# Attention stage: row factors of the LayerNorm turned by VectorE and stored in 128-byte pieces, two buffers; batch 3's V and the last maxima moved

### Which function is being tuned?

```python
def _layernorm(x, axis=-1, eps=1e-05):
    return (x - mean(x)) / sqrt(var(x) + eps)
# x (4, 2048, 512), ctx (4, 77, 512), f32; 16 heads of 32
Q, K, V = split(_layernorm(x) @ Wq.T), split(ctx @ Wq.T), split(ctx @ Wq.T)
x = x + softmax(Q @ K.T / sqrt(32)) @ V @ Wo.T
# then x + FFN(_layernorm(x)): 1408 inner columns, weights and activations
# fake-quantised to int8 codes, silu(gate) * up
```

### Which lines change?

The factors of a block are written into four columns of a [128, 32] tile, which VectorE transposes in squares of 32, and each of the four squares is stored as 4 rows of 128 bytes. The statistics of tiles 8 to 63 are taken 11 slots ahead and not 9, those of tiles 0 to 7 still 9 ahead; so slots -3 and -2 take two tiles each. The store is issued the slot after the factors are computed, and the broadcast load the slot after that. The variances and the broadcast row have two buffers, and the ring of x tiles four. The scales of the down weights go to DRAM in the same way, once. V of batch 3 is projected in slot 1 and not -2 (V of batch 2 stays in -3). In slot 60, the maxima matmuls of the last item come behind the output projection of that slot. TensorE's wait for the copies of V moves behind the scores. The factors of block 1 are copied ahead of the wait for the query projection.

```diff
-RINGS, RINGX = 2, 4
+RINGS, RINGX = 4, 4
+SQ = 32
-        rsb = sb("a_rsb", [P, TOK])
+        rsb = sb("a_rsb", [P, 2, TOK])
-        rs = sb("a_rs", [P, TT])
+        rs = sb("a_rs", [P, SQ])
+        rsT = sb("a_rsT", [P, SQ])
+        def measured_at(k):
+            ns = [k + 9, k + 11]
+            return [Item(n) for n, lo, hi in ((ns[0], 0, 2 * TT), (ns[1], 2 * TT, STEPS)) if lo <= n < hi]
...
 # SyncE
-                    if k % 4 == 2 and (n := at(k, 6)) and n.block > 1:
+                    if k % 4 == 1 and (n := at(k, 7)) and n.block > 1:
                         sp.wait_ge(rs_rdy, n.block + 1)
-                        for t in range(TT):
-                            sp.dma_start(rs_d[n.block, t], rs[:, t:t + 1]).then_inc(rs_out, 16)
-                    if k % 4 == 3 and (n := at(k, 5)) and n.block > 1:
-                        sp.wait_ge(rs_out, 16 * TT * (n.block - 1))
-                        sp.wait_ge(q_scaled, n.n)
-                        sp.dma_start(rsb[:], rs_d[n.block].rearrange("t p a -> a (t p)").to_broadcast([P, TOK])).then_inc(rsb_in, 16)
+                        for q in range(0, P, SQ):
+                            sp.dma_start(rs_d[n.block, :, q:q + SQ], rsT[q:q + TT]).then_inc(rs_out, 16)
+                    if k % 4 == 2 and (n := at(k, 6)) and n.block > 1:
+                        sp.wait_ge(rs_out, 16 * (P // SQ) * (n.block - 1))
+                        sp.wait_ge(q_scaled, n.n - TT)
+                        sp.dma_start(rsb[:, n.par], rs_d[n.block:n.block + 1].rearrange("b t p -> b (t p)").to_broadcast([P, TOK])
+                                     ).then_inc(rsb_in[n.par], 16)
...
 # VectorE, when the last tile of a block has been measured
-                        nc.vector.tensor_tensor(rs[:], rt[:], r0[:], ALU.mult).then_inc(rs_rdy, 1)
+                        if n.block < 2:
+                            nc.vector.tensor_tensor(rs[:, 0:TT], rt[:], r0[:], ALU.mult).then_inc(rs_rdy, 1)
+                        else:
+                            own.step(nc.vector.tensor_tensor(rs[:, 0:TT], rt[:], r0[:], ALU.mult))
+                            nc.vector.transpose(rsT[:], rs[:]).then_inc(rs_rdy, 1)
...
 # TensorE (the copy of V on ScalarE alike)
-                    if (n := at(k, 3)):
-                        ... maxima of item k + 3
-                    if (n := at(k, -7)):
-                        ... output projection of item k - 7
-                    if 2 <= k + 5 < BATCH:
-                        project_v(k + 5)
+                    if at(k, 4):
+                        maximum(at(k, 3))
+                    project(at(k, -7))
+                    if not at(k, 4):
+                        maximum(at(k, 3))
+                    if k == -3:
+                        project_v(2)
+                    if k == 1:
+                        project_v(3)
```

More of the change, by code:

```diff
@@ L106, in xattn_ffn @@
     dn_d = dram("dn_d", [KT, P, INNER], BF16)
-    dsc_d = dram("dsc_d", [KT, P, 1], F32)
-    rs_d = dram("rs_d", [BLOCKS, TT, P, 1], F32)
+    dsc_d = dram("dsc_d", [KT, P], F32)
+    rs_d = dram("rs_d", [BLOCKS, TT, P], F32)
     x_t = x.rearrange("b (n p t) d -> (b n) t p d", t=TT, p=P)
@@ L188 @@
 WCODES = 2 * IT + DCH * KT
+WROWS = 2 * IT + KT
 GU_CHUNKS = ((0, 4), (4, 8), (8, IT))
@@ L241, in attend @@
         dmax = sb("w_dmax", [P, DCH])
-        dsc = sb("w_dsc", [P, KT])
+        dsc = sb("w_dsc", [P, SQ])
+        dscT = sb("w_dscT", [P, SQ])
         bst = sb("a_bst", [P, 2, 6])
         bst1 = sb("a_bst1", [P, 6])
-        mv = sb("a_mv", [P, TT, 2])
+        mv = sb("a_mv", [P, 2, TT, 2])
         hold = sb("a_hold", [P, 1])
@@ L261, in attend @@
         wq_in = [sem(f"a_wq_in{n}") for n in range(2)]
+        rsb_in = [sem(f"a_rsb_in{n}") for n in range(2)]
         w_raw_in = [sem(f"w_raw_in{r}") for r in range(2)]
@@ L264, in attend @@
         w_out = [sem(f"w_out{r}") for r in range(2)]
-        ds_out = sem("w_ds_out")
+        ds_out, ds_turned = sem("w_ds_out"), sem("w_ds_turned")
         cx_in, id_in, mask_in, clip_in, p_hi, p_lo, k_done, k_hi, k_lo, kbd_rdy, v_done, v_rdy, esig_rdy = (sem("p_" + n) for n in (
@@ L268, in attend @@
         w_measured, w_scaled, w_coded, w_cast = (sem("w_" + n) for n in ("measured", "scaled", "coded", "cast"))
-        (w_in, c_in, cx_lo, wo_hi, wo_lo, consts, mx_zero, statted, r0_rdy, rs_rdy, rs_out, rsb_in, r_turned, rsb_rdy,
+        (w_in, c_in, cx_lo, wo_hi, wo_lo, consts, mx_zero, statted, r0_rdy, rs_rdy, rs_out, r_turned, rsb_rdy,
          xT_h, xT_l, q_done, q_scaled, qT_h, qT_l, scored, m_scored, maxed, m_turned, mT_rdy, exped,
@@ L272, in attend @@
          wc_hi, wc_lo, own_d, own_a) = (sem("a_" + n) for n in (
-             "w_in", "c_in", "cx_lo", "wo_hi", "wo_lo", "consts", "mx_zero", "statted", "r0_rdy", "rs_rdy", "rs_out", "rsb_in", "r_turned", "rsb_rdy",
+             "w_in", "c_in", "cx_lo", "wo_hi", "wo_lo", "consts", "mx_zero", "statted", "r0_rdy", "rs_rdy", "rs_out", "r_turned", "rsb_rdy",
              "xT_h", "xT_l", "q_done", "q_scaled", "qT_h", "qT_l", "scored", "m_scored", "maxed", "m_turned", "mT_rdy", "exped",
@@ L284, in at, with xs_turn, block_measured @@
             return Item(k + lag) if 0 <= k + lag < STEPS else None
+        def measured_at(k):
+            ns = [k + 9, k + 11]
+            return [Item(n) for n, lo, hi in ((ns[0], 0, 2 * TT), (ns[1], 2 * TT, STEPS)) if lo <= n < hi]
+        turn_of = {n.n: i for i, n in enumerate(n for k in SLOTS for n in measured_at(k))}
+        def xs_turn(n):
+            return turn_of[n.n] - TT
+        def block_measured(b):
+            return 1 + max(turn_of[TT * b + g] for g in range(TT))
         def projection(n):
@@ L353, in _ @@
                         sp.dma_start(x1_d[n.block, :, n.g], xr[:, n.g]).then_inc(x1_out[n.g], 16)
-                    if (n := at(k, 10)) and n.block > 0:
-                        after(sp, statted, n.n - RINGS + 1)
-                        sp.dma_start(xs[:, n.n % RINGS], x_t[n.block, n.g]).then_inc(xs_in[n.n % RINGS], 16)
+                    for n in measured_at(k + 1):
+                        if n.block > 0:
+                            m = xs_turn(n)
+                            if m >= RINGS:
+                                sp.wait_ge(statted, TT + m - RINGS + 1)
+                            sp.dma_start(xs[:, m % RINGS], x_t[n.block, n.g]).then_inc(xs_in[m % RINGS], 16)
                     if (n := at(k, 11)) and n.n >= RINGX:
@@ L365, in _ @@
                         load_weight(w)
[L366 to L372, removed]
+                    if k == W_FIRST + WSTEPS + 6:
+                        sp.wait_ge(ds_turned, 1)
+                        for q in range(0, P, SQ):
+                            sp.dma_start(dsc_d[:, q:q + SQ], dscT[q:q + KT]).then_inc(ds_out, 16)
+                    if k == W_FIRST + WSTEPS + 8:
+                        sp.wait_ge(ds_out, 16 * (P // SQ))
+                        sp.dma_start(dscale[:], dsc_d.rearrange("(o r) p -> o (r p)", o=1).to_broadcast([P, D])).then_inc(ds_in, 16)
                         for r in range(2):
                             sp.wait_ge(w_out[r], 16 * (WCODES // 2))
+                    if k % 4 == 1 and (n := at(k, 7)) and n.block > 1:
+                        sp.wait_ge(rs_rdy, n.block + 1)
+                        for q in range(0, P, SQ):
+                            sp.dma_start(rs_d[n.block, :, q:q + SQ], rsT[q:q + TT]).then_inc(rs_out, 16)
                     if k % 4 == 2 and (n := at(k, 6)) and n.block > 1:
-                        sp.wait_ge(rs_rdy, n.block + 1)
-                        for t in range(TT):
-                            sp.dma_start(rs_d[n.block, t], rs[:, t:t + 1]).then_inc(rs_out, 16)
-                    if k % 4 == 3 and (n := at(k, 5)) and n.block > 1:
-                        sp.wait_ge(rs_out, 16 * TT * (n.block - 1))
-                        sp.wait_ge(q_scaled, n.n)
-                        sp.dma_start(rsb[:], rs_d[n.block].rearrange("t p a -> a (t p)").to_broadcast([P, TOK])).then_inc(rsb_in, 16)
+                        sp.wait_ge(rs_out, 16 * (P // SQ) * (n.block - 1))
+                        sp.wait_ge(q_scaled, n.n - TT)
+                        sp.dma_start(rsb[:, n.par], rs_d[n.block:n.block + 1].rearrange("b t p -> b (t p)").to_broadcast([P, TOK])
+                                     ).then_inc(rsb_in[n.par], 16)
                     c = k - (STEPS - 4)
@@ L461, in root @@
                 def root(b):
-                    act.wait_ge(statted, TT * (b + 1))
-                    nc.scalar.activation(lnv[:], mv[:, :, 1], ACT.Ln, bias=epsb[:, 0:1]).then_inc(own_a, 1)
+                    act.wait_ge(statted, block_measured(b))
+                    nc.scalar.activation(lnv[:], mv[:, b % 2, :, 1], ACT.Ln, bias=epsb[:, 0:1]).then_inc(own_a, 1)
                     act.wait_ge(own_a, b + 1)
@@ L497, in _ @@
                         nc.scalar.activation(xT[:, n.par, 0, n.g], xt32[:, n.n % RINGX], ACT.Copy).then_inc(xT_h, 1)
```

(91 more changed lines are left out.)

### What did one profiled run look like?

One profiled execution on the slowest core, in us unless ns is written; L12 is line 12 of the kernel. 1 busy time (PEld: TensorE's weight loads), 2 busy tenths in 40 slices (PEclk: granted clock), 3 DMA queues, 4 the chain that ended last, 5 costly groups with the idle time before them and its releaser, 6 DMA issues. The chain is left out here.

```text
span 1136.4 us, 17267 instructions
## 1 busy us (share of the span) xinstructions
PE 1101.0 (97%) x6173; PEld 621.7 (55%) x6203; DVE 794.3 (70%) x1394; ACT 621.2 (55%) x765; POOL 385.9 (34%) x317
## 2 busy tenths in 40 slices
PE   9888999999999999999999999999999999999988
PEld 7645665666666666666664644444444444444433
DVE  6646776777767666766654667777777777786667
ACT  4355555555555555555545366666666664865340
POOL 6555444454444454444321100000000000275655
PEclk9989999999999999999999999999999999999999
DMA  7345889779957686867338537676767522899995
GB/s 246 103 93 43 193 199 163 128 192 196 178 113 182 170 176 114 176 175 141 57 56 231 192 107 255 217 255 213 259 213 259 176 57 93 331 412 426 427 416 217
DMA packets 130773, 223.00 MB, mean 196 GB/s; under 512 B 67328, under 2 KB 76160, under 8 KB 118784
## 3 DMA queue, kind: packets, MB, share of 16 engines
q1 hardware_dynamic: 130688, 221.90, 68.2%
HBM read 137.15 MB, written 72.51 MB: 185 GB/s over the span
## 5 line engine op out<-in xcount | busy, mean ns | idle before, releaser
L732 PE MATMUL a_Q<-a_xT,wq 128*128 128x512 f32 x768 | 198.2, 408 | 1.9 <-DVE a_q L613 1.9
L902 ACT ACTIVATE e_sg<-e_G,x_gus 128x512 f32<-128x512 f32 x176 | 119.2, 686 | 114.5 <-PE e_G L995 110.0
L958 DVE SCALAR_TENSOR_TENSOR h<-e_U,x_gus,e_sg 128x512 f32<-128x512 f32 x176 | 131.9, 749 | 70.1 <-PE e_U L999 42.6
L420 POOL TENSOR_TENSOR a_aT<-a_att,a_aT 128x512 fp32r<-128x512 f32 x64 | 82.7, 1292 | 287.9 <-ACT a_aT L493 287.9
L999 PE MATMUL e_U<-e_cT,gu 128*128 128x512 bf16 x690 | 178.8, 379 | 0.7
L995 PE MATMUL e_G<-e_cT,gu 128*128 128x512 bf16 x690 | 178.8, 379 | 0.7
L1105 POOL TENSOR_TENSOR x<-x,c_y 128x512 f32<-128x512 f32 x32 | 51.7, 1648 | 365.3 <-DVE c_y L1134 354.9
L767 PE MATMUL a_O<-a_wo,a_aT 128*128 128x512 f32 x720 | 175.3, 392 | 0.0
L732 PEld LDWEIGHTS a_Q<-a_xT,wq 128*128 128x128 f32 x768 | 143.2, 193 | 55.5 <-issue 26.8
L1178 PE MATMUL c_Y<-dn,gu 128*128 128x512 bf16 x660 | 143.8, 379 | 5.4 <-DVE gu L1127 5.4
L767 PEld LDWEIGHTS a_O<-a_wo,a_aT 128*128 128x128 f32 x720 | 132.2, 188 | 27.6 <-issue 2.5
(11 more groups left out here) (137 smaller groups left out, 1343.6 us busy)
## 6 DMA issues: line engine op xcount, KB each, us to landing
x<-x_d SPq DMA_DIRECT2D x24, 1024.0 KB, 6.3
h_d<-h SPq DMA_DIRECT2D x24, 1024.0 KB, 4.1
h<-h_d SPq DMA_DIRECT2D x11, 1536.0 KB, 17.3
a_xr<-in_x SPq DMA_DIRECT2D x64, 256.0 KB, 4.4
a_xt<-in_xT SPq DMA_DIRECT2D x64, 256.0 KB, 5.5
x_d<-a_xr SPq DMA_DIRECT2D x64, 256.0 KB, 3.7
a_xs<-in_x SPq DMA_DIRECT2D x60, 256.0 KB, 5.3
h<-h_d SPq DMA_DIRECT2D x11, 1280.0 KB, 19.9
```

Of the source, the lines that this page charges most:

```text
L420: nc.gpsimd.tensor_tensor(aT[:, n.par, 1, n.g], att[:], aT[:, n.par, 0, n.g].bitcast(F32), ALU.subtract).then_inc(aT_l, 1)
L732: mm = nc.tensor.matmul(Q[:], wq[:, wp, j, P * n.g:P * (n.g + 1)], xT[:, n.par, xp, j], start=(ins == 0), stop=(ins == 3 * KT - 1))
L902: nc.scalar.activation(sg[:, s], G[:, t % GU], ACT.Silu, scale=gus[:, t:t + 1]).then_inc(silued, 1)
L958: nc.vector.scalar_tensor_tensor(out=h[:, place(u, p), t], in0=U[:, t % GU], scalar=gus[:, IT + t:IT + t + 1], in1=sg[:, s], op0=ALU.mult, ...
```

### What were the times without the change?

| | |
|---|---|
| median of 3 runs | 1135.25 us (1135.02 to 1139.03) |
| the profiled execution | 1138.15 us, span 1136.4 us |
| TensorE busy, whole span | 1101.0 us (97%) |
| VectorE, ScalarE, GpSimd busy | 794.3, 621.2, 385.9 us |
| TensorE busy in 220 to 600 us | 100%, save 0.03 us |
| TensorE's mean granted clock | 0.991 of full speed |
| one projection of V (12 matmuls) on TensorE | 2.9 us |
| loads of the broadcast factors | 14, 5.4 us each to landing (4.5 to 8.7) |
| SyncE's queue waiting for the factors (L379), 20 to 240 us | 33.3 us, 5 times |
| SyncE's queue waiting for their stores (L384), 20 to 240 us | 24.1 us, 5 times |

### What did the forecast say?

TensorE was taken to bound the attention stage. Terms of 7.9, 5.0, 5.0 and 3.9 us sum to 21.8 us; less 4.8 us, 1135.2 - 17.0 gives about 1118 us, range 1110 to 1129.

### What happened to the run time?

The kernel now needs 1.5% less time.

| | before | changed |
|---|---|---|
| median | 1135.97 us (1135.02 to 1139.03, 4 runs) | 1118.75 us (1118.54 to 1118.99, 4 runs) |
| ratio to before | | 0.9848, 95% interval 0.9834 to 0.9862 |
| span of the profiled execution | 1136.4 us | 1117.2 us |
| TensorE's mean granted clock | 0.991 | 0.998 |

The medians differ by 17.2 us, the two profiled spans by 19.2 us, because the profiled execution of the kernel before was one of its longer ones (1138.15 us of device time).

What follows compares the result with a forecast made beforehand.

Steps and rivals of the forecast that it cites:

- The holes are the only thing to win: Attention stage: TensorE never stops from 220 to 600 us; only holes before 220 us and one at the end can be won.
- The late row of block 2: Block 2's factors: TensorE idle 5.6 us, then scores and query projection at the lower clock; all 7.9 us expected back.
- The like hole near 190 us: A later block's factors, 187 to 203 us: 1.7 us idle and about 3.4 us of clock, 5.0 us to win.
- The 3.0 us wait in slot 6: Slot 6: TensorE's wait for a held-up exponential mostly goes as the chain moves to slot 4; 5.0 us together with slot 60.
- Head start, 128-byte pieces and second buffer: Block 2's factors: statistics two slots ahead, 16 packets instead of 512 and a second buffer together return all 7.9 us.
- The 2.0 us wait in slot 60: End of the attention stage: the output projection fills TensorE's 2.0 us wait; 5.0 us together with slot 6.
- V of batch 3 fills the hole in slot 1: Slot 1: 2.2 us idle and 1.7 us of clock, filled by 2.9 us of V work; 3.9 us at best.
- 4.8 us were taken off: Deduction of 4.8 us for VectorE's transposes in slots 0 and 4 and four statistics crowded into slots -3 and -2.
- The stated rival: Crowded slots and longer VectorE chains around slots 0 to 4 open larger holes: 1142 us; chance of slower 0.04.

### Why the prediction came out as it did

The forecast was 1118 us, 17 us less than before, from holes in TensorE's work in the attention stage; measured were 1118.75 us and 17.2 us less. Distances between traces are given below by slot: they compare the start of VectorE's multiplication of Q with the factors, one per slot. The main cause of the gain is that the LayerNorm factors of a block are computed two slots sooner, so that their way through DRAM and back ends before they are wanted, and VectorE's chain for them falls outside the slot of the first weight pieces. With that head start alone in the factor path (4-byte stores, a single broadcast buffer) the kernel took 1117.6 us, where before took 1133.74 us on the same chip. In another set of runs it took 1118.29 us with the head start and 4-byte stores, and 1130.96 us when the old slots were put back as well, beside 1133.5 us for before: 12.7 of 15.2 us. Every one of these kernels has the ring of four x tiles, which the head start was built with; it was not put back to two, but in the kernel of 1130.96 us it does not prevent the hole.

- **The holes are the only thing to win, and 220 us on gives nothing.** Held for the 220 to 600 us. From slot 19 to slot 59 the distance between the two traces goes from 17.56 to 17.17 us.
- **The late row of block 2 costs 7.9 us (5.6 idle, the rest low clock).** Measured 8.2 us between slots 3 and 5. With the old slots and 4-byte stores put back the same hole is there again: VectorE 3.10 us on the row, TensorE 5.25 us idle, then a query projection of 4.51 us where 3.03 is normal. The price was right, but the row was not all of it: about 2.5 of the 5.6 us by which VectorE was late there were a wait for an x tile that was queued behind the same 4-byte stores.
- **The like hole near 190 us costs 5.0 us.** The profiled execution of before lost 4.7 us there, slots 15 to 19, but that the factors' late row was enough for it is not shown. With the old slots and 4-byte stores VectorE again waited 1.49 us for the row (1.74 before), while TensorE idled 0.47 us (1.66 before) with no lower clock behind it, and 1.1 us was lost. The rest is open: it may belong to the ring of two x tiles (VectorE waited 3.50 us for such a tile there before, and 2.52 us with the ring of four), or to that one execution, which took 1138.15 us where the medians of before were 1133.5 to 1135.97.
- **The 3.0 us wait in slot 6 goes, since the chain for the factors moves away from the first weight pieces.** Measured 2.7 us. With the old slots but 128-byte stores it came back as 3.29 us idle, with 1.6 us of low clock that the same wait in the kernel before (3.05 us) did not bring, and its timeline shows the links: chain, weight scale, ScalarE 4.39 us, late exponential.
- **Head start, 128-byte pieces and second buffer were booked together for the row.** This step did not tell its parts apart, and beside the head start the other two added nothing. The 4-byte stores with the new slots took 1118.29 us. The 128-byte pieces matter only where the path is late: with the old slots, and the second buffer in both, 1122.5 us, against 1130.96 us with 4-byte stores, 8.5 us. Either the head start or the pieces keep the row in time; only without both is it late. Whether the pieces would do it with a single row buffer was not run. The head start also closes the hole of slot 6, so it is the one that pays alone.
- **The 2.0 us wait in slot 60 is filled.** Held: 2.0 us in the traces, and with the maxima put back ahead of the projection 1120.74 us, 2.0 us more. That this time agrees so well is partly chance: in its trace the wait also brought 1.6 us of lower clock, and its four executions lie between 1119.91 and 1122.2 us.
- **V of batch 3 fills the hole in slot 1, for 3.9 us.** This step missed. The hole was 2.2 us and V is 2.9 us of work, but the head start puts the chain of block 2 into slot 0, where it takes VectorE 3.7 us (46.34 to 50.07), so the maxima come late and TensorE still stands 1.40 us in slot 1. In slot -2, which V left, and the two behind it TensorE waits 0.3 to 0.9 us each for VectorE. All of this up to slot 3 brings 1.3 us. The move itself is worth more than that, because it hides the new chain: with V put back alone the kernel took 1121.2 us, 2.5 us above the changed kernel and 2.3 us by the traces, with 4.18 us idle in slot 1.
- **4.8 us were taken off for VectorE's transposes and the crowded slots.** The sum of the terms was 21.8 us, and the medians gave 17.2 us, so the size was right, in part by luck. A transpose takes 0.21 us. The 2.6 us that the V term was too high account for part of the deduction, and the chain in slot 0 is behind them, as was feared. The other 2.0 us were not foreseen: the sum was read from an execution of before whose span was long, and the traces differ by 19.2 us where the medians differ by 17.2.

The stated rival, that the crowded slots open larger holes than they close (1142 us), has a true core: against the kernel with the old slots and 128-byte stores the changed one is 1.6 us later in slot 1, where the chain in slot 0 shows, and 1.1 us later from slot 2 on. It stays small because V of batch 3 stands in slot 1: with V put back TensorE idled 4.18 us there and not 1.40.

### What carries over to other kernels?

Where one engine is full almost everywhere, list its few idle places and price each with the low clock behind it: here TensorE's waits in the attention stage fell by 11.9 us (from 17.4 to 5.5) and the span by 19.2. A transfer with enough lead may be slow; ask how late the value may be wanted before making the transfer fast, and let a run with the slow transfer and the new slot decide. When a chain is moved ahead, look at what its new slot has to hide it; here it was another piece of work, moved for its own reason, that did so.

### What did the runs show of the hardware?

- **Element stores are slow to complete, and hold what is queued behind them.** 512 pieces of 4 bytes took 7.8 us from the end of their issue to the next transfer that waited for them, 16 pieces of 128 bytes at most 1.0 us, for the same 2 KB. An x tile (256 KB) issued right behind the 4-byte stores was taken 8.0 us after its issue, where the median to landing of these tiles was 4.9 us in that kernel. The Trainium skill, page "DMA: Bandwidth & Descriptors", section "Specifications", puts the least size for full rate at 512 bytes. Both sizes here lie below it, and the traces show that they still differ by nearly 8 times; the number of pieces changes with their size, so the runs do not tell which of the two counts.
- **Small VectorE operations stretch under GpSimd.** In the changed kernel a product of [128, 4] took 1.21 us, one of the same shape alone 0.16:

```profile
47.08 1.29 POOL L464 TENSOR_TENSOR a_wo<-p_wo,a_wo 128x512 fp32r<-128x512 f32 x1
47.17 1.21 DVE L660 SCALAR_TENSOR_TENSOR a_rt<-a_mv,a_rt 128x4 f32<-128x4 f32 x1
48.32 1.28 POOL L448 TENSOR_TENSOR a_xT<-a_xt,a_xT 128x512 fp32r<-128x512 f32 x1
48.42 1.22 DVE L662 TENSOR_SCALAR a_rt<-a_rt 128x4 f32<-128x4 f32 x1
49.67 0.16 DVE L666 TENSOR_TENSOR a_rs<-a_rt,a_r 128x4 f32<-128x4 f32 x1
```

  Each long one starts just behind a GpSimd operation and ends with it (47.08 + 1.29 = 48.37, and 47.17 + 1.21 = 48.38). So the chain of four small operations and the transpose takes 3.7 us, where four at 0.16 us and the transpose at 0.21 would be some 1 us, an estimate. By the Trainium skill, page "SBUF — State Buffer", section "SBUF: two separate sides", the two engines share a pair of ports as "an exclusive lock, not a bandwidth split"; this trace agrees.
- **The length of a hole does not say whether the lower clock follows.** In the kernel before, two holes were followed by an output projection at full speed:

```profile
104.00 0.83 PE L755 MATMUL a_S<-a_kbd,a_qT 128*128 128x308 f32 x4 [3.05 <-ACT a_pr L490]
104.67 2.92 PE L767 MATMUL a_O<-a_wo,a_aT 128*128 128x512 f32 x12
...
602.02 0.83 PE L755 MATMUL a_S<-a_kbd,a_qT 128*128 128x308 f32 x4 [1.99 <-ACT a_pr L490]
602.68 2.90 PE L767 MATMUL a_O<-a_wo,a_aT 128*128 128x512 f32 x12
```

  With the maxima of slot 60 alone put back ahead of it, the same projection took 4.50 us behind the same 1.99 us, and in the kernel before a hole of 1.66 us near 195 us was followed by a query projection of 5.07 us in place of 3.0. The Trainium skill, page "TensorE: Matmul & The Clock Gate", section "What's actually happening", says that from run to run the same kernel differs in how many matmuls it runs at the low clock from its start. The drops here are in the middle of the kernel. In one set of runs of the kernel before the two shortest executions had a granted clock of 0.994 and the two longest 0.990. Its time lay between 1131.59 and 1135.43 us in that set and between 1130.81 and 1134.69 in the other, and the changed kernel, with few holes left, between 1118.54 and 1118.99.
